# A four-layer graph network on one core: which last chunks the sync engine fetches row by row

## What was changed

SP fetches the last chunk of every sixth super-chunk in layers 1 and 2b (before: every eighth, and two in 14), and of four in 22 in layers 0, 2a and 3 (before: every sixth). That makes 31, 32, 35, 32 and 35 chunks for the layers 0, 1, 2a, 2b and 3, instead of 28, 24, 32, 27 and 32. In layer 1, 128 rows are now spread over six streams in pieces of 21 or 22 rows, where they were spread over eight in pieces of 16.

```diff
-SP_SUPERS = [range(SHARED + 6, SUPERS - 1, 6), range(8, SUPERS - 1, 8), range(6, SUPERS - 1, 6),
-             [s for s in range(6, SUPERS - 1, 2) if s % 14 in (6, 0)], range(6, SUPERS - 1, 6)]
+EVERY_SIX = list(range(6, SUPERS - 1, 6))
+FOUR_IN_22 = [s for s in range(6, SUPERS - 1, 2) if s % 22 in (6, 12, 18, 0)]
+SP_SUPERS = [[s for s in FOUR_IN_22 if s > SHARED + 2], EVERY_SIX, FOUR_IN_22, EVERY_SIX, FOUR_IN_22]
...
-                piece = P // (SP_SUPERS[1][1] - SP_SUPERS[1][0])
+                spacing = SP_SUPERS[1][1] - SP_SUPERS[1][0]
+                ends = [min((s + 1) * P // spacing, P * len(SP_SUPERS[1])) for s in range(SUPERS)]
                 for s in range(SUPERS):
                     if s % SLOTS == 0:
                         windows = starts_of(sp, registers, s)
                     if s > 1:
                         sp.wait_ge(pre_done, s)
                     stream_straight(s, windows[s % SLOTS])
-                    if (s + 1) * piece <= P * len(SP_SUPERS[1]):
-                        some_rows(1, s * piece, (s + 1) * piece)
+                    some_rows(1, ends[s - 1] if s else 0, ends[s])
```

## The program it belongs to

```python
# each layer: x = layernorm(x + layer(x))
# 0: h = x + segment_sum(x[src], dst);  elu(h @ W1 + b1) @ W2 + b2
# 1: m = relu(concat(x[src], x[dst], edge_attr) @ mW1 + mb1) @ mW2 + mb2
#    mlp(concat(x, segment_sum(m, dst)))
# 2a: h = l2norm(mean(x[src]) @ Wl1 + b1 + x @ Wr1);  h = relu(batchnorm(h))
# 2b: l2norm(l2norm(mean(h[src]) @ Wl2 + b2 + h @ Wr2) + x)
# 3: segment_sum over edges of (x[src] @ weight[edge_type])
```

## Baseline

| | before |
|---|---|
| median of 3 runs | 9609.34 us |
| the profiled execution | 9619.31 us, span 9617.4 us |
| POOL busy | 7173.0 us (75%), 7594 instructions |
| PE busy | 4963.2 us (52%) |
| DVE busy | 2600.4 us (27%) |
| ACT busy | 1301.3 us (14%) |
| chain that ended last | POOL 71%, issue 23%, PE 3% |
| row fetches of SP, layers 0, 1, 2a, 2b, 3 | 3584, 3072, 4096, 3456, 4096 |

### One profiled run, no edit

The page is one execution under the profiler, slowest core; times in us unless marked ns, Lnnn a source line. Parts: engine busy times, 40 slices in busy tenths (PEclk is TensorE's granted clock), DMA queues, the critical chain, the costliest instruction groups (busy, mean ns, idle before and its releaser), DMA issues.

```text
span 9617.4 us, 127811 instructions
## 1 busy us (share of the span) xinstructions
PE 4963.2 (52%) x23790; PEld 4268.2 (44%) x23791; DVE 2600.4 (27%) x6055; ACT 1301.3 (14%) x2785; POOL 7173.0 (75%) x7594
## 2 busy tenths in 40 slices
PE   4555545566766666344444445666666633333333
PEld 3444444456666666333333334454554522222222
DVE  2222222234444444111121223333333311111111
ACT  1111111111111111000000002222222200000000
POOL 7777777777777777777777777777777667777777
PEclk6555555577777777555555555555555555555555
DMA  3111111133333333111111112233232211111111
GB/s 76 34 34 34 35 34 35 34 93 95 95 95 96 94 95 92 29 31 31 32 31 32 31 31 72 81 82 82 80 84 81 77 31 30 30 30 30 30 30 29
DMA packets 460729, 529.13 MB, mean 55 GB/s; under 512 B 220578, under 2 KB 287616, under 8 KB 459848
## 3 DMA queue, kind: packets, MB, share of 16 engines
q0 software_dynamic: 242880, 349.17, 17.0%
q1 hardware_dynamic: 93785, 88.18, 3.3%
q10 hardware_dynamic: 123247, 83.52, 3.0%
HBM read 442.93 MB, written 77.29 MB: 54 GB/s over the span
## 4 chain that ended last, share of the span: by engine, by line
POOL 71%; issue 23%; PE 3%; ACTq 1%; DVE 1%; ACT 1%; SPq 0%; DMA 0%; POOLq 0%; DVEq 0%
POOL G L520 71%; PE PH L1282 1%; PE PAG L1282 1%; ACTq L383 1%; ACTq L391 1%; SPq L422 0%; PE NA L1282 0%; ACT G L755 0%; PE NB L1282 0%; DVE G L1153 0%; DMA G<-h_tab,SRC 0%; DMA rel_tab<-STG 0%; ACT STG L680 0%; ACT XT L590 0%; ACT Y L663 0%
## 5 line engine op out<-in xcount | busy, mean ns | idle before, releaser
L1282 PE MATMUL PAG<-OH,G 128*64 128x96 f32 (+2 forms) x12126 | 2294.0, 383 | 3737.0 <-DMA G<-rel_tab,IDX 985.7
L1282 PEld LDWEIGHTS PAG<-OH,G 128*64 128x64 f32 (+2 forms) x12126 | 2096.4, 253 | 3966.8 <-issue 3420.6
L520 POOL DMA_INDIRECT G<-rel_tab,IDX x1507 | 1423.4, 945 | 514.7 <-issue 459.8
L520 POOL DMA_INDIRECT G<-far_tab,SRC x1527 | 1442.7, 945 | 485.5 <-issue 465.6
L520 POOL DMA_INDIRECT G<-h_tab,SRC x1524 | 1440.4, 945 | 479.4 <-issue 463.0
L520 POOL DMA_INDIRECT G<-in_x,SRC x1525 | 1442.2, 946 | 475.9 <-issue 464.5
L520 POOL DMA_INDIRECT G<-x_tab,SRC x1507 | 1424.2, 945 | 476.8 <-issue 459.4
L941 DVE TENSOR_TENSOR AGG<-AGG,PAG 64x96 f32 (+2 forms) x980 | 245.2, 250 | 5441.4 <-PE PAG L1282 5430.0
L905 DVE TENSOR_TENSOR OH<-CONST,DREL 128x768 f32<-128x768 f32 x980 | 926.7, 946 | 3.2 <-issue 2.3
L1282 PE MATMUL PAG<-OH,HT 128*128 128x96 f32 x3126 | 617.3, 379 | 582.1 <-ACT HT L748 578.3
L1282 PEld LDWEIGHTS PAG<-OH,HT 128*128 128x128 f32 x3126 | 574.2, 283 | 628.8 <-ACT HT L748 624.2
(11 more groups left out here) (173 smaller groups left out, 3896.4 us busy)
## 6 DMA issues: line engine op xcount, KB each, us to landing
GROWS<-x_tab SPq DMA_DIRECT2D x4096, 0.2 KB
GROWS<-rel_tab SPq DMA_DIRECT2D x4096, 0.2 KB
GROWS<-in_x SPq DMA_DIRECT2D x3584, 0.2 KB
GROWS<-h_tab SPq DMA_DIRECT2D x3456, 0.5 KB
rel_tab<-STG ACTq DMA_DIRECT2D x200, 250.0 KB
GROWS<-far_tab SPq DMA_DIRECT2D x3072, 0.5 KB
GROWS<-x_tab ACTq DMA_DIRECT2D x3072, 0.2 KB
GROWS<-rel_tab ACTq DMA_DIRECT2D x3072, 0.2 KB
```

The source lines that it names most:

```text
L520: pool.indirect_dma_start(out=G[:, h, j, 0:tabs[p].shape[1]], out_offset=None, in_=tabs[p], in_offset=bass.IndirectOffsetOnAxis(ap=numbers ...
L1282: return nc.tensor.matmul(dst, lhsT, rhs, start=start, stop=stop, skip_group_check=True)
```

## Timing with the edit

New time over old: 1.0053, so slower.

The changed kernel took 9659.91 us (median of 8 runs, 9653.86 to 9664.32) against 9608.75 us (8 runs of the kernel before beside it): ratio 1.0053, 95% interval 1.0042 to 1.0064, so 51 us slower. The two profiled executions differ by 42 us (9661.15 and 9619.31 us); the one of before lay some 10 us above its median.

What follows compares the result with a forecast made beforehand. POOL's gathers were taken to bound the kernel, with SP becoming the limit of layer 1. Gains of 15 us elsewhere and 5 us lost in layer 1 gave -10 us: 9599 us, 8 in 10 between 9581 and 9621 us.

Steps and rivals of the forecast that it cites:

- What bounds the kernel: Whole kernel: POOL bounds it, the chain of waits running 71% through its indirect gathers, 1.25 us each inside a layer.
- 15 us: Layers 0, 2a, 2b and 3: the gain from fewer POOL gathers, 3 x 3.75 us plus about 4 in 2b.
- Who limits layer 1: Layer 1: SP's step of about 9.8 us passes the 9.7 us POOL needs, so POOL's ten us are lost.
- layer 1's cost: Layer 1: SP's last streams come late, perhaps 5 us more, beside the loss of POOL's ten us.
- the sum: Whole kernel: -15 us from the other layers and +5 us from layer 1 make -10 us, so 9599 us.
- The added part: SP's step in layer 1: 5.33 more rows at 0.33 us and a sixth of a 2 us register load, 2.1 us.
- The base: SP's step with 16 rows in layer 1: 7.7 us, from two steps that took 15.4 us without a wait.
- The way to the other side: Layer 1: jitter between SP and POOL makes a step 9.95 us, adding 35 us, ending at 9629 us; no own chance.

## Afterwards

### Why the prediction was wrong

**What bounds the kernel: right.** It was said that POOL's indirect gathers bound the kernel, at 1.25 us each. In the four layers that stayed bound by them, 14 gathers fewer, with layer 1 left as it was, made the kernel 17 us faster (ratio 0.9982, 0.9972 to 0.9992); 14 x 1.25 is 17.5 us, and 15 us had been forecast. SP's fetches kept up there; in layer 2a barely, where SP's waits for a free buffer fell from 106.2 to 12.1 us.

**Who limits layer 1: right.** It was said that SP, which in layer 1 also streams three tiles per super-chunk, would pass POOL and make its eight saved gathers worthless. In the trace after, SP waits 1.6 us inside the layer (338.6 before) and VectorE waits 1094.6 us for SP's tiles (37.8 before).

**How much that costs: wrong, and this is the step that failed.** A step of SP (three streams and its row fetches) was put at 9.8 us, and layer 1's cost at 5 us net; it measured 10.14 us and layer 1 grew by 63 us. Over 191 steps 0.34 us is 65 us, about the whole miss of the sum (forecast 9599 us, measured 9660). The added part was sized right (2.1 us for 5.33 more rows and a sixth of an address read). The base, a step with 16 rows, was mis-sized: 7.7 us, from two steps at the layer's start that held no wait. Two steps are not a period here. Every fourth step also reads four window registers (0.56 us and a register operation of 0.10 us), 0.17 us a step, and that read fell outside the two. The step of the kernel before less its listed waits, 9.65 - 1.8 = 7.85 us, would have held it, and with the 2.1 us would have given 9.95. A run in which SP made one more address read in every step and nothing else took 10.22 us a step, which less that read of 2.19 us puts the unhindered step at 8.03 us. The 0.18 us between 7.85 and 8.03 is explained only in part. Once SP no longer waited, some of its own instructions took longer: the median read of 32 addresses in layer 1 went from 2.08 us (before) to 2.15 (after), its longest from 2.18 to 2.66, and the longest issue of a streamed tile (near_tab) from 0.39 to 1.38 us. Why they did, no run isolates.

**The way to the other side was named and priced too low.** It was said that jitter between SP and POOL could make a step 9.95 us and end at 9629 us. That a longer step makes the kernel slower was right. The step was longer still, and its cause was not jitter: SP waits 1.6 us in the whole layer.

**What softened the loss.** SP issued the streams of step 191 94 us later after the start than before (1937.2 against 1843.1 us), and the layer grew by only 63 us. From that stream to the next layer's first gather took 79.6 us before and 48.5 after. POOL was ahead at the end: its last gather of the layer was issued 3 us before SP's last streams, where it came 19 us behind them before. So the last steps ran at the pace of the streams. The prediction allowed for this about rightly: 9.8 and 9.95 us a step put SP's stream of step 191 29 and 57 us later, and it priced them at 5 and 35 us.

**The main cause of the measured outcome.** In layer 1 the sync engine's instruction time per super-chunk went above what POOL needs for its gathers: 10.14 us a step, where the kernel before took 9.65 and the same gathers with a faster SP took 9.60. With layer 1 alone changed the kernel took 9670.18 us, 60 us more than before. With every transfer of the changed kernel kept and three of every four address reads of layer 1 left out (1.1 us a step) it took 9585.57 us, 74 us less than the changed kernel. And with the other layers changed but layer 1 fetching every eighth super-chunk as before, no further row there, it took 9592.64 us; reading the same addresses three or four times as often made that 9675.4 and 9889.25 us: a loss of this kind from instruction time alone. So it is not the row transfers, nor the landing of the tiles behind them in the queue.

The Trainium skill, Trainium Kernel Development and Optimization, section Key Constraints, says that issuing DMAs from several engines saves only the sequencer's issue time. These runs agree: what moving a chunk to SP costs and saves here was issue time on each side (1.25 us of POOL against 128 x 0.33 us and four reads of 2.15 us of SP), and leaving out SP's reads with the same DMAs gave the time back.

### What to carry to other kernels

Before moving work to a helper engine (here SP), write down its whole period in each stage, over enough steps to hold everything that recurs (here four), and multiply the shortfall by the number of steps: 0.34 us too little was 65 us. A helper with 1.8 us of wait in a 9.65 us step is not free for 2.1 us more, and the step less its waits understated the real period by 0.18 us, so keep a margin beyond the sum. Decide it by stage: the same move paid where SP had nothing else to do and cost where it also streamed.

### What the runs showed of the hardware

- A read of 32 words from SBUF into SP's registers took 2.07 to 2.16 us in layer 1 and 2.17 to 2.21 us in the other layers (medians), one of 16 words on ScalarE's queue 1.23 us, one of four words on SP 0.56 us. A single-row DMA is issued every 0.32 to 0.33 us, so four reads were a sixth of what 128 rows cost SP. In a step of the changed kernel they came to 1.4 us, more than the 0.5 us by which SP passed POOL.
- Where POOL was not held up, its gathers came every 1.25 us in every kernel; one trace (addresses read three times as often) showed 947 instead of 944 ns a gather, which over 7,576 gathers is 23 us of span. A difference of that size between two profiled executions need not come from the kernel.
